# Attention masks as TensorE products, and the last output rows of attention inside the first MLP group, in a three-stage transformer kernel on 8 cores

**Profiler page.** The page is one execution under the profiler, slowest core; times in us unless marked ns, Lnnn a source line. Parts: engine busy times, 40 slices in busy tenths (PEclk is TensorE's granted clock), DMA queues, the critical chain, the costliest instruction groups (busy, mean ns, idle before and its releaser), DMA issues.

```text
span 3479.3 us, 46169 instructions; the slowest of 8 cores (3457.4 to 3479.3 us)
## 1 busy us (share of the span) xinstructions
PE 3109.4 (89%) x17890; PEld 1476.7 (42%) x17890; DVE 1500.8 (43%) x2715; ACT 863.2 (25%) x1324; POOL 1147.6 (33%) x1088
## 2 busy tenths in 40 slices
PE   5877787778866999999999988898499999999999
PEld 2434443334433444444444533444244444444446
DVE  2555655668863222222222227888422222222222
ACT  1211112546651111111111115666211111111111
POOL 4355536434423222222222135444232122212212
PEclk9988998889988999999999999999699999999999
DMA  9767659778779354454434265666943223232312
GB/s 185 146 162 181 171 147 210 107 163 169 182 173 258 85 118 105 93 109 102 109 86 94 67 132 114 157 157 173 257 167 98 67 91 97 74 88 79 94 37 85
DMA packets 411484, 451.58 MB, mean 130 GB/s; under 512 B 283138, under 2 KB 318210, under 8 KB 410242
## 3 DMA queue, kind: packets, MB, share of 16 engines
q1 hardware_dynamic: 364530, 346.38, 37.1%
q0 software_dynamic: 46736, 102.26, 16.6%
HBM read 303.30 MB, written 173.02 MB: 137 GB/s over the span
## 4 chain that ended last, share of the span: by engine, by line
PE 74%; DVE 10%; DMA 6%; SPq 5%; ACT 2%; issue 2%; POOL 2%; DVEq 0%; POOLq 0%; ACTq 0%
PE m_pu L1596 36%; PE m_pd L1611 18%; PE a_pr L1238 5%; PE p_qp L854 4%; PE p_yp L908 3%; DVE a_pT L1362 2%; PE a_pr L1304 2%; DMA a_oT<-a_ot 1%; DMA wA<-WkT 1%; PE p_yp L838 1%; DVE p_den L962 1%; SPq L740 1%; PE a_av L1287 1%; PE a_sc L1260 1%; ACT a_pT L1431 1%
## 5 line engine op out<-in xcount | busy, mean ns | idle before, releaser
L1596 PE MATMUL m_pu<-wA,m_w 128*128 128x512 bf16 (+3 forms) x4752 | 972.5, 367 | 0.0
L1596 PEld LDWEIGHTS m_pu<-wA,m_w 128*128 128x128 bf16 x4752 | 465.0, 98 | 504.5
L1707 ACT ACTIVATE wA<-m_pu,m_b1c 128x512 bf16<-128x512 f32 (+3 forms) x378 | 250.8, 664 | 1679.5 <-PE m_pu L1596 1679.5
L1611 PE MATMUL m_pd<-m_w,m_h 128*128 128x512 bf16 x2208 | 502.1, 381 | 14.2 <-DVE m_xr L1689 14.2
L1678 DVE SCALAR_TENSOR_TENSOR m_h<-m_pu,m_b1c,wA 128x512 bf16<-128x512 f32 (+3 forms) x288 | 207.8, 721 | 641.7 <-ACT wA L1707 641.6
L1431 ACT ACTIVATE a_pT<-a_sc,a_nb 128x1024 bf16<-128x1024 f32 (+1 forms) x344 | 362.2, 1102 | 181.0 <-PE a_sc L1260 179.6
L1611 PEld LDWEIGHTS m_pd<-m_w,m_h 128*128 128x128 bf16 x2208 | 216.6, 98 | 276.8 <-DVE m_xr L1689 14.6
L1689 DVE TENSOR_TENSOR m_xr<-m_pd,m_xr 128x512 f32<-128x512 f32 x138 | 95.4, 692 | 522.1 <-PE m_pd L1611 499.9
L1717 POOL TENSOR_TENSOR m_rs<-m_rs,mhalf 128x1 f32<-128x1 f32 x69 | 39.3, 569 | 816.8 <-DVE m_rs L1638 816.8
L1362 DVE TENSOR_TENSOR a_pT<-a_pT,a_mul 128x256 bf16<-128x256 bf16 (+1 forms) x476 | 252.4, 568 | 114.0 <-ACT a_pT L1431 113.7
L1596 PE MATMUL m_pu<-wA,w1a 128*128 128x512 bf16 (+3 forms) x1440 | 296.7, 367 | 0.0
(11 more groups left out here) (125 smaller groups left out, 3137.7 us busy)
## 6 DMA issues: line engine op xcount, KB each, us to landing
xfsp<-p_xf SPq DMA_DIRECT2D x39, 512.0 KB, 3.3
a_xr<-xfsp SPq DMA_DIRECT2D x35, 512.0 KB, 5.8
xasp<-a_xr SPq DMA_DIRECT2D x35, 512.0 KB, 4.3
m_xr<-xasp SPq DMA_DIRECT2D x35, 512.0 KB, 5.0
xlsp<-m_xr SPq DMA_DIRECT2D x35, 512.0 KB, 2.9
a_xr<-xlsp SPq DMA_DIRECT2D x35, 512.0 KB, 5.4
xbsp<-a_xr SPq DMA_DIRECT2D x35, 512.0 KB, 4.2
m_xa<-xasp SPq DMA_DIRECT2D x34, 512.0 KB, 7.3
```

Source lines behind the costliest of these rows:

```text
L1596: m = e.matmul(M.PU[at][:, lo:w], M.w1_cols(kc, pr * 256 + part * 128), M.hT[gi % 2][:, kc * 512 + lo:kc * 512 + w], start=kc == 0, stop=k ...
L1611: m = e.matmul(M.PD[nh][:, :], M.h3(kc, i * 128, i * 128 + 128), sap(M.w2, kc * 1024 + nh * 512, [[1, 512]]), start=kc == 0, stop=kc == NC ...
L1707: e.activation(ge[:, lo:w], M.PU[at + 1][:, lo:w], AF.Gelu, bias=M.b1c[:, 2 * pr + 1:2 * pr + 2])._wait_ge(*K.t_up(li, gi, pr, 1)).then_in ...
```

**Old kernel.**

| | before |
|---|---|
| time of three runs | 3475.29, 3632.01 and 3865.16 us |
| profiled execution | 3480.87 us, span of the slowest core 3479.3 us |
| cores | 3457.4 to 3479.3 us, granted clock 0.955 to 0.961 |
| busy over the span | PE 89%, DVE 43%, POOL 33%, ACT 25% |
| chain that ended last | PE 74%, DVE 10%, DMA 6%, SPq 5% |
| block attention, 90 to 546 us | PE busy 373.12 us of 456, clock 0.91 |
| attention of layer 0, 580 to 1047 us | PE busy 360.40 us of 467, DVE 327.06, clock 0.91 |
| attention of layer 1, 2060 to 2482 us | PE busy 362.31 us of 422, DVE 329.35, clock 0.95 |
| between attention and MLP, 1047 to 1083.1 us | PE busy 6.95 us of 36.1, DMA share 0.97 |
| between attention and MLP, 2482 to 2517 us | PE busy 5.18 us of 35, DMA share 1.00 |

**Reference program.**

```python
# x: (4, 8192, 1024)
x = x + block_attention(layernorm(x))      # blocks of 128 rows, causal, one head of 1024, p = e / (sum(e) + 1e-6)
y = layernorm(x)
for l in range(2):                         # "layer"
    h = shift_token(y)                     # second half of the columns comes from the row above
    q, k, v = split(h @ wqkv[l])           # 8 heads of 64
    q, k = l2norm(q) * q_scale, l2norm(k) * k_scale
    q, k = rotary_xpos(q, k)
    # window of 512: a row sees keys i - 512 .. i, the rest is masked before the softmax
    y = y + local_attention(q, k, v) @ wo[l]
    h = layernorm(shift_token(y)) * ln_g + ln_b
    a, g = split(h @ w1[l] + b1[l])        # hidden 2730
    y = y + (a * gelu(g)) @ w2[l] + b2[l]
x = x + y
```

**Patch.**

- The masks of attention (`mul`) become additive, 0 and -30000. TensorE adds them into the score bank as a product with the identity matrix, two matmuls for each masked stretch, before the exponential. VectorE's minimum and its signal are gone.
- The output rows of the last three blocks (`p`, `st`) are computed after the fifth, sixth and seventh pair of column blocks of the MLP's first group. The first group's scaling (`turn`) stands ahead of them. Constants and memory that overlap with them are written after the tenth pair (`rest`). gelu's buffer of layer 0 gets memory of its own.
- Part 1 of w1 is loaded one group of attention earlier; parts 2 and 3 are both issued within the MLP's first group. Residual rows of the MLP are loaded somewhat earlier.
- The sum of squares is a step of its own (`sum`), after the output steps of its slot; GpSimd's add of t1 and t2 comes ahead of its maximum.
- In block attention, 1e-6 is added to the sums of the exponentials by ScalarE; VectorE only takes the reciprocal.

```diff
@@ -248,6 +248,7 @@
                 yield from one("xload", j + 4)
             yield from proj(j, 1)
             yield from behind[0]
+            yield from one("sum", j)
             if not 5 <= j <= 7:
                 yield from proj(j, 2)
             if j == 7:
@@ -281,9 +282,10 @@
                 seq += [slot(j, (mid, end))] if j < NB else ([one("n", j - 1), one("r", j - 1)] if j == NB else []) + [mid, end]
                 if j == NB:
                     seq += [one("consts"), one("fetch", 0, 0), one("fetch", 0, 1)]
+                if g == NG - 2 and j >= NB:
+                    seq += [one("w1", 1, kc) for kc in range(4 * (i - 2), 4 * (i - 2) + 4)]
                 if g == NG - 1:
                     seq += [one("row", 0, i), one("flip", 0, i), one("fetch", *mlp_rows[i + 2])]
-                    seq += [one("w1", 1, kc) for kc in (2 * i, 2 * i + 1)]
             yield from paced(itertools.chain(*seq), self.pieces, 7)
...
                     for u in us:
-                        add("edge", g, hp, u)
+                        add("exp", g, hp, u)
...
         for i in range(len(groups[last])):
-            add("res", last, i)
             for _ in out_o(last, i):
                 pass
-        for kc in range(8):
-            add("w1", 2, kc)
         for i in range(len(groups[last])):
-            for c in range(3 * i, min(3 * i + 3, 8)):
-                add("turn", 0, c)
-            for nh in range(2):
-                add("p", last, i, nh, nh)
-            add("st", last, i)
+            add("res", last, i)
+        for c in range(8):
+            add("turn", 0, c)
...
         def weights():
-            for kc in range(8):
-                add("w1", 3, kc)
+            for kc in range(16):
+                add("w1", 2 + kc // 8, kc % 8)
                 yield 1
...
+                if gi == 0 and 4 <= pr < 4 + len(GROUPS[-1]):
+                    for nh in range(2):
+                        add("p", NG - 1, pr - 4, nh, nh)
+                    add("st", NG - 1, pr - 4)
+                if gi == 0 and pr == 9:
+                    add("rest")
...
-                if pr == 15:
-                    add("res", gi, 0)
+                if pr in (13, 15, 17) and (pr - 13) // 2 < n:
+                    add("res", gi, (pr - 13) // 2)
...
-                    if nh == 0 and i + 1 < n:
-                        add("res", gi, i + 1)
+                    if nh == 0 and i == 2 and n == 4:
+                        add("res", gi, 3)
...
-        self.gel = [wide[:, 12288 + i * 512:12800 + i * 512] for i in range(2)]
+        if li == 0:
+            self.gel = [sb(pfx + f"gel{i}", [128, 512], BF16) for i in range(2)]
+        else:
+            self.gel = [wide[:, 12288 + i * 512:12800 + i * 512] for i in range(2)]
...
-            e.tensor_scalar(dn[:, 4:4 + n], dn[:, 0:n], 1e-6, None, ALU.add)._wait_ge(*K.a_exp(g)).then_inc(*K.v_dn.up(g))
-            e.reciprocal(dn[:, 4:4 + n], dn[:, 4:4 + n])._wait_ge(*K.v_dn(g)).then_inc(*K.v_den.up(g))
+            e.reciprocal(dn[:, 4:4 + n], dn[:, 4:4 + n])._wait_ge(*K.a_dn(g)).then_inc(*K.v_den.up(g))
...
+            dn = B.den[g % 2]
+            if g == 0:
+                e.wait_ge(*K.v_const("small"))
+            e.activation(dn[:, 4:4 + n], dn[:, 0:n], AF.Identity, bias=K.small[:, 0:1])._wait_ge(*K.a_exp(g)).then_inc(
+                *K.a_dn.up(g))
...
+    j, dst = GROUPS[g][i], K.xbsp if li else K.xasp
+    e.wait_ge(*K.v_p(li, j, 1))
+    e.dma_start(out=dst[j * 128:(j + 1) * 128, :], in_=K.A[li].xr[j % 4][:]).then_inc(
+        *K.st[j % 4].up("o", li, j, by=16))
...
+def tensor_p(K, e, li, g, i, nh, z, pr_free):
...
+def vector_p(K, e, li, g, i, nh, z):
...
+            runs = mask_runs(tl, n)
+            if (g, hp) == (1, 0) and runs:
+                e.wait_ge(*K.c[0]("mul", li))
...
-                                 start=kb == tl[0][0], stop=kb == tl[-1][0], tile_position=(64 * h, 0))
+                                 start=kb == tl[0][0], stop=not runs and kb == tl[-1][0],
+                                 tile_position=(64 * h, 0))
                     if kb == tl[0][0] and h == 0 and sc_free[at]:
                         m._wait_ge(*sc_free[at])
+            for c, s, k in runs:
+                for h in range(2):
+                    m = e.matmul(S[:, h * 512 + c * 128:h * 512 + (c + k) * 128], K.ident[:],
+                                 sap(A.mul, s * 128, [[1, k * 128]]), start=False, stop=c == runs[-1][0])
             m.then_inc(*K.t_sc.up(*((li, g, hp, u) if (hp, u) != (3, len(banks) - 1) else (li, g, 3))))
...
-                e.wait_ge(*K.v_m(li, g, hp, masked_banks(banks, n)[-1]))
...
+            tensor_p(K, e, li, *a, pr_free)
+    K.pr_free[li] = pr_free
...
-            if s == 1:
-                k = h0 // 64
-                e.tensor_reduce(A.nr[j % 2][:, k:16], sap(A.sq[j % 2], h0, [[64, 16 - k], [1, 64]]), AX.X,
-                                ALU.add).then_inc(*K.v_sum.up(li, j))
-        elif name == "edge":
-            g, hp, u = a
-            n = len(groups[g])
-            runs = mask_runs(tiles(n, key_min(g, b_lo))[u], n)
-            if runs:
-                if (g, hp) == (1, 0):
-                    e.wait_ge(*K.c[0]("mul", li))
-                for c, s, k in runs:
-                    o = sap(A.pT[hp % 2], u * 1024 + c * 128, [[512, 2], [1, k * 128]])
-                    m = e.tensor_tensor(o, o, sap(A.mul, s * 128, [[0, 2], [1, k * 128]]), ALU.min)
-                    if c == runs[0][0]:
-                        m._wait_ge(*K.a_e(li, g, hp, u))
-                m.then_inc(*K.v_m.up(li, g, hp, u))
+        elif name == "sum":
+            j = a[0]
+            h0 = first_col(j)
+            k = h0 // 64
+            e.tensor_reduce(A.nr[j % 2][:, k:16], sap(A.sq[j % 2], h0, [[64, 16 - k], [1, 64]]), AX.X,
+                            ALU.add)._wait_ge(*K.a_sq(li, j, 1)).then_inc(*K.v_sum.up(li, j))
...
-            k, m = h0 // 64, A.nr[j % 2]
+            e.tensor_tensor(A.t1[j % 2][:, h0:D], A.t1[j % 2][:, h0:D], A.t2[j % 2][:, h0:D], ALU.add)._wait_ge(
+                *K.v_rope(li, j, 1)).then_inc(*K.g_add.up(li, j))
+        elif name == "sum":
+            j = a[0]
+            k, m = first_col(j) // 64, A.nr[j % 2]
             e.tensor_scalar(m[:, k:16], m[:, k:16], 1e-24, None, ALU.max)._wait_ge(*K.v_sum(li, j)).then_inc(*K.g_max.up(li, j))
-            e.tensor_tensor(A.t1[j % 2][:, h0:D], A.t1[j % 2][:, h0:D], A.t2[j % 2][:, h0:D], ALU.add).then_inc(
-                *K.g_add.up(li, j))
...
-    for j in range(NB - 4, NB):
-        e.wait_ge(*K.st[j % 4]("o", li, j))
-    e.dma_start(out=M.b2r[:], in_=K.b2r_in[li]).then_inc(*K.c[3].up("b2r", li, by=16))
     for name, *a in plan:
-        if name == "fetch":
+        if name == "st":
+            sync_st(K, e, li, *a)
+        elif name == "rest":
+            for j in range(NB - 4, NB):
+                e.wait_ge(*K.st[j % 4]("o", li, j))
+            e.dma_start(out=M.b2r[:], in_=K.b2r_in[li]).then_inc(*K.c[3].up("b2r", li, by=16))
...
+        elif name == "p":
+            tensor_p(K, e, li, *a, K.pr_free[li])
...
-        e.memset(sap(M.h3a, 0, [[512, 16], [1, skip]]), 0.0)
-        e.memset(sap(M.wide, 13312, [[512, 5], [1, skip]]), 0.0)
-    e.memset(M.h3(21, 0, 512), 0.0).then_inc(*K.v_const.up("zero", li))
+        e.memset(sap(M.h3a, 0, [[512, 16], [1, skip]]), 0.0).then_inc(*K.v_const.up("zero"))
...
+        elif name == "p":
+            vector_p(K, e, li, *a)
+        elif name == "rest":
+            if skip:
+                e.memset(sap(M.wide, 13312, [[512, 5], [1, skip]]), 0.0)
+            e.memset(M.h3(21, 0, 512), 0.0).then_inc(*K.v_const.up("zero", li))
...
-            if pr == 0 and gi == 0:
+            if gi == 0 and pr == 0 and skip:
+                e.wait_ge(*K.v_const("zero"))
+            if gi == 0 and pr == 16:
                 e.wait_ge(*K.v_const("zero", li))
...
-    mku = np.where(ii[:, None] >= ii[None, :], 3e38, 0.0)
-    mkl = np.where(ii[:, None] <= ii[None, :], 3e38, 0.0)
+    mku = np.where(ii[:, None] >= ii[None, :], 0.0, NEG)
+    mkl = np.where(ii[:, None] <= ii[None, :], 0.0, NEG)
```

More of the change, by code:

```diff
@@ L599, in memory @@
         self.mhalf, self.ones8 = sb("mhalf", [128, 16]), sb("ones8", [128, 8])
+        self.small = sb("small", [128, 1])
         self.flag, self.flago = sb("flag_t", [128, 1]), sb("flago_t", [128, 8])
@@ L603, in memory @@
         self.B = self.overlay(BlockMem)
-        self.A, self.M = [], []
+        self.A, self.M, self.pr_free = [], [], {}
         for li in range(2):
@@ L636, in signals @@
         self.v_max, self.a_exp = self.mark("v_max"), self.mark("a_exp")
-        self.v_dn, self.v_den = self.mark("v_dn"), self.mark("v_den")
+        self.a_dn, self.v_den = self.mark("a_dn"), self.mark("v_den")
         self.t_y, self.v_y, self.t_p = self.mark("t_y"), self.mark("v_y"), self.mark("t_p")
@@ L645, in signals @@
```

(41 more changed lines are left out.)

**Forecast.** TensorE was taken to bound the kernel, with its idle time to be won. From 3477 us, 30 (block attention), 36 (stage ends) and 3 (masks) gave about 3410, set to 3415 us for waits that move; range 3370 to 3465.

**Outcome.** Change in run time: -2.5%.

The changed kernel takes 3384.57 us in the median of four runs, and its ratio to the kernel before is 0.9747, 95% interval 0.9723 to 0.977: about 88 us less of 3473. The comparison is with the undisturbed runs of the kernel before (3471.74 and 3475.29 us), since its plain median, 3553.65 us, holds disturbed ones. 3415 us was forecast, with a range of 3370 to 3465.

The account below looks back on a forecast made before the run.

Parts of the forecast that it names:

- the step from the sum of 3408 us to 3415: Whole kernel: 3477 - 30 - 36 - 3, about 3410 us, raised to 3415 as some waits will move to other owners.
- the starting time: Whole kernel: the time before the change, taken as 3477 us, from which the gains were subtracted.
- Block attention: Add of 1e-6 moves to ScalarE; most of TensorE's 37.6 us wait of p_yp products goes: 30 us less.
- Stage ends: Before each layer's MLP: it starts 21 and 24 us sooner, output-row products stay at about 5 us per layer; net 36 less.
- the fifth pair: MLP's first group: transposes that land as before are in time for this pair, about 14 us into the MLP.
- Masks: Attention: mask products at 55 and 108 ns add 62 us in all; fewer waits and a higher clock return 65 to 70.
- 0 to 5 us less for masks and clock: Attention, both layers: net of mask products against TensorE's waits and clock, entered in the sum as 3 us less.
- The strongest way to the other side: Attention already bound by TensorE, 86% busy in layer 1; mask products cost 100 ns, attention loses 80 us, kernel 3495 us.

**Why the prediction was right, and where its steps missed.**

The forecast was 3415 us, and 3384.6 were measured: the direction held and the size was 31 us short. The main cause of the gain is one small instruction of block attention. VectorE's add of 1e-6 to the sums of the exponentials was held for 5 us in the median, ten times, until GpSimd's queued adds were done, and TensorE waited behind it. With this add alone moved to ScalarE the kernel took 3425.1 us, 48 us less of the 88. The stage ends alone gave 33 us, the masks as products alone cost 12 us, and the full change with only the sum of squares put back at its old place was 19 us slower than the full change (ratios 0.9801 and 0.9747). The four come to -48 - 33 + 12 - 19 = -88 us, the whole result; the last of them has an interval of 18 us to either side. Of the 31 us that the forecast was short, 18 are block attention, 7 the step from the sum of 3408 us to 3415, which was made for waits that move to other owners, and 4 the starting time, 3477 us where 3473 was measured.

**Block attention: right in its mechanism, too small in its size.** The prediction read the 5 us as VectorE being held off by GpSimd and took 30 us, "most of" the 37.6 us that TensorE's last products of that stage (p_yp) waited behind the group. The stage lost 48.4 us, from 544.2 to 495.8. The mis-sized term, 30 us for 48.4, has two parts. The wait went whole, not in part: TensorE's idle time in the stage fell by 38 us, from 82.9 to 45.1. And the clock paid as well, which the prediction had counted only in attention: the granted clock of the stage rose from 0.91 to 0.95, which means fewer stretches at 1.2 and more at 2.4 GHz, and TensorE's busy time for the same work fell by 12.7 us. That the form of the instruction was the cause was shown on VectorE itself: the same add written as a reduction took 163 ns and the kernel 3425.8 us, while written with a second tensor in SBUF it took 4.9 us in the median and the kernel 3477.9 us, no better than before. The Trainium skill, SBUF — State Buffer, section "Who interferes with whom", says that a VectorE instruction contends with GpSimd when it runs in a two-port mode, or when it has two inputs in SBUF and GpSimd's instruction reads SBUF, and that a reduction on trn2 does not. The runs agree: 4.9 us with two inputs, 163 ns as a reduction; in which mode the first form, of 5.1 us, ran, no run here shows. The Trainium skill also says there that whoever comes first keeps the ports for its whole instruction. The trace agrees and adds that the second may be passed over more than once: an add that started at 333.79 us waited for three GpSimd instructions, of 2.3 us each, of which two had not begun by then.

**Stage ends: right, in the size partly by luck.** The prediction said that the first MLP group was ready to start 21 and 24 us before it did, because TensorE waited for the transposes of the last output rows, and took 36 us net. The gap between the last a_av (scores times values) and the first m_pu (the first product of the MLP) fell from 36.4 and 37.2 us to 10.8 and 10.6, 52 us together; this part of the change alone gave 33 us. In between lie 5 us of output products per layer, a wait of 4 to 7 us for weights behind them, and attention stages that were 5 us longer each, as TensorE waited 11 us more for transposed queries. One step was not seen: at the end of layer 0's MLP, which had been called busy without a break, TensorE waited 14.2 us for m_xr, the residual rows, because their load was issued at 2042.2 us only, in SyncE's queue behind the loads of the next stage. With the whole part in place this wait is gone; the earlier residual loads, which are there for it, were not tried by themselves. So 14 us that were not counted on made up for 11 us of longer attention that were not foreseen. The transposes came in time for the fifth pair, as said.

**Masks: the price of the products was right, and a term beside it was missing.** The prediction took 55 and 108 ns for a mask product of 128 and 256 columns, 62 us in all, and said that TensorE's waits and its clock would give back 65 to 70 us. In a row, the products take 56 to 65 and 109 to 119 ns from the start of one to the start of the next, 60 to 66 us in all. The term put at nothing is the change of kind: scores use 64 rows of the array and the mask products 128, and a change costs TensorE 96 ns towards the scores (a product of 512 columns takes 312 instead of 216 ns before them) and 85 ns back. There were 370 such changes before and 688 with the masks as products; the 318 more are an estimated 29 us. The rows show 85 us for the mask products and 4 us more for the scores. Against these 89 us stood 52 us less idle time in the two attention stages and 22 us by which the other products ran shorter, beside a granted clock that rose from 0.91 and 0.95 to 0.93 and 0.97. With the masks alone changed the two stages were 16 us longer and the kernel 12 us. The Trainium skill, TensorE: Matmul & The Clock Gate, section "Back-to-back issue gap", gives about 81 ns for a sustained pair of weight load and 128-column product; by that the 816 short products would take an estimated 66 us. They took 66.9 us from start to start, 82 ns each, but as a mean of 56 to 65 ns in a row and 152 ns before scores; and the rows of such pairs in block attention go at 56 ns. For a row the measurement decides, not the 81 ns.

**The place of the sum of squares (of queries and keys, for their norm): not priced at all.** The prediction counted the masks as all that changes in attention. A sum of 1.21 us on VectorE stood ahead of the reciprocals and of a_ot, for which the next a_av waits. With the sum behind them, TensorE's wait for a_ot fell from 34.5 to 19.6 us, and this is what brought attention back to its old length: 499.3 and 428.8 us with the sum at its old place, 484.5 and 420.5 with it moved. GpSimd's maximum and add changed their order with it, and how much of the 23 us is theirs is not shown. That the forecast of 0 to 5 us less for masks and clock is near the 7 us that the masks and the sum gave together is luck: a loss of 12 us that was not seen met a gain of 19 that was not seen.

**The strongest way to the other side,** that attention is bound by TensorE, the products cost 100 ns each because of their weight loads, and attention loses 80 us, came near in its price and missed in its reason and outcome. With the changes of kind a product costs 93 ns (89 us for 952), but in a row, with a weight load each, they follow each other every 56 to 65 ns; and the masks lost 12 us, not 80, because most of the time that they filled was idle time of TensorE itself.

Left open: what in the change of the stage ends makes TensorE wait 11 us more for transposed queries (the earlier load of w1 was not tried by itself), and how the sum's place and GpSimd's order share their 23 us.

**What to carry to other kernels.**

Look at a tiny VectorE instruction whose median is far above its minimum, and at what GpSimd runs at that moment: here four numbers per row cost 48 us. Rewriting the form as a reduction helped as much here as moving the work to another engine. When work goes from an engine that others wait for to the one that is nearly full, price it from start to start of such products, not by busy time, and count how often it makes TensorE change between products on 64 and on 128 rows; the order of what stays on the relieved engine can then be worth more than the move.

**What the runs showed of the hardware that I had not expected.**

A scalar_tensor_tensor with both tensors in SBUF was held up to 7.0 us beside GpSimd, while the same form with one of them in PSUM never took more than 0.753 us. GpSimd instructions that start after VectorE's one still go first; here they followed each other without a pause (5.5 us for three of 2.3 us). A change between products on 64 and on 128 rows of the array cost TensorE 85 to 96 ns, more than a mask product of 128 columns itself, which takes 56 to 65 ns in a row.
